# Attention and routed FFN on eight cores: full-height bf16 matmuls become pairs of 64-row matmuls in twelve of sixteen slots

**Profile.** How to read it: one execution, slowest core, us unless ns; L and a number is a source line. 1 busy time by engine, 2 the same in 40 slices (tenths; PEclk the granted TensorE clock), 3 DMA queues, 4 the chain that set the end, 5 groups by cost and what they waited for, 6 DMA issues and landing times.

```text
span 842.2 us, 17226 instructions; the slowest of 8 cores (837.8 to 842.2 us)
## 1 busy us (share of the span) xinstructions
PE 807.5 (96%) x5126; PEld 436.1 (52%) x5190; DVE 508.0 (60%) x1128; ACT 616.4 (73%) x1291; POOL 203.0 (24%) x166
## 2 busy tenths in 40 slices
PE   3899999999999999999999999999999999999998
PEld 3445444454645555464555546455554645553556
DVE  4553476666665666666566666656666665446566
ACT  3686886777777777877777787777777777778821
POOL 0000131502323050232305023230502323052430
PEclk9797999999999999999999999999999999999999
DMA  8847320131302213130211313022131301103002
GB/s 248 180 133 162 64 105 9 51 115 51 111 3 101 64 51 114 51 113 1 101 63 52 113 51 114 1 101 63 51 113 51 114 1 51 64 1 151 14 38 100
DMA packets 13319, 66.05 MB, mean 78 GB/s; under 512 B 1968, under 2 KB 3504, under 8 KB 6320
## 3 DMA queue, kind: packets, MB, share of 16 engines
q1 hardware_dynamic: 11472, 59.89, 20.4%
q0 software_dynamic: 1760, 5.08, 3.8%
HBM read 49.33 MB, written 16.78 MB: 78 GB/s over the span
## 4 chain that ended last, share of the span: by engine, by line
PE 91%; issue 3%; ACT 2%; DMA 2%; DVE 1%; SPq 0%; ACTq 0%; DVEq 0%
PE ps_x L558 16%; PE ps_o L600 13%; PE ps_m L575 13%; PE ps_o L598 13%; PE ps_m L699 13%; PE ps_m L669 7%; PE ps_m L651 6%; PE ps_m L633 4%; DMA s_E<-wq 2%; PE ps_m L704 2%; ACT s_E L1548 1%; PE ps_m L615 1%; PE ps_o L749 1%; PE ps_m L718 0%; ACT s_wq L1636 0%
## 5 line engine op out<-in xcount | busy, mean ns | idle before, releaser
L1548 ACT ACTIVATE s_E<-ps_x 128x1024 bf16<-128x1024 f32 x512 | 520.8, 1022 | 166.2 <-PE ps_x L560 165.0
L600 PE MATMUL ps_o<-s_E,s_vs 128*128 128x512 bf16 x512 | 194.0, 379 | 4.6 <-issue 2.9
L598 PE MATMUL ps_o<-s_E,s_vs 128*128 128x512 bf16 x464 | 176.9, 381 | 0.9 <-DVE s_vs L1041 0.9
L699 PE MATMUL ps_m<-s_h,s_wwt 128*128 128x256 bf16 x960 | 121.5, 273 | 0.1
L575 PE MATMUL ps_m<-s_wv,s_h1T 128*128 128x512 bf16 x497 | 118.8, 379 | 2.6 <-issue 2.1
L482 POOL TENSOR_TENSOR s_xsq<-s_x 128x1024 f32<-128x1024 f32 x15 | 28.4, 1892 | 375.8 <-DVE s_x L1229 375.8
L699 PEld LDWEIGHTS ps_m<-s_h,s_wwt 128*128 128x128 bf16 x960 | 90.4, 98 | 26.1 <-issue 13.5
L1548 ACT ACTIVATION_READ_ACCUMULATOR s_E<-ps_x 128x1 f32 x512 | 102.2, 200 | 0.0
L558 PE MATMUL ps_x<-s_qn,s_kn 64*128 64x512 bf16 x256 | 99.9, 390 | 1.6 <-ACT s_qn L1613 0.8
L558 PE MATMUL ps_x<-s_qn,s_ks 64*128 64x512 bf16 x256 | 97.1, 379 | 4.1 <-ACT s_E L1548 3.7
L560 PE MATMUL ps_x<-s_qn,s_ks 64*128 64x512 bf16 x256 | 100.0, 391 | 0.0
(11 more groups left out here) (144 smaller groups left out, 1022.4 us busy)
## 6 DMA issues: line engine op xcount, KB each, us to landing
s_x<-xt SPq DMA_DIRECT2D x15, 1024.0 KB, 6.0
y<-s_x SPq DMA_DIRECT2D x15, 1024.0 KB, 4.2
s_xg<-xn SPq DMA_DIRECT2D x14, 1024.0 KB, 5.0
s_ks<-s_kn SPq DMA_DIRECT2D x30, 128.0 KB, 3.7
s_wwt<-wk SPq DMA_DIRECT2D x2, 1024.0 KB, 11.3
s_E<-wq SPq DMA_DIRECT2D x2, 1024.0 KB, 19.4
s_wv<-wv POOLq DMA_DIRECT2D x2, 1024.0 KB, 11.7
s_wwt<-wwt POOLq DMA_DIRECT2D x1, 2048.0 KB, 19.4
```

The source lines that it names most:

```text
L598: e.matmul(ps_o[:, 0:512], w, et[:, 0:512], start=(i % 16 == 0), stop=(i % 16 == 15))
L600: e.matmul(ps_o[:, 512:1024], w, et[:, 512:1024], start=(i % 16 == 0), stop=(i % 16 == 15)).then_inc(p_o, 1)
L699: e.matmul(out[:, o * 256:(o + 1) * 256], wwt[:, w0:w0 + 128], h2[:, d * 256:(d + 1) * 256], start=(d == 0), stop=False)
L1548: e.activation(etile(g), ps_x[g % 2][:], AF.Exp, bias=0.0, scale=SCALE, accum_out=spart[b % 2][:, i:i + 1]).then_inc(a_e, 1)
```

**Starting point.**

| what | value |
|---|---|
| median time | 843.01 us |
| the profiled execution: its time | 843.78 us |
| its span on the slowest core (core 6) | 842.2 us |
| spans of the eight cores | 837.8 to 842.2 us |
| granted TensorE clock, mean of a core | 0.988 to 0.996 of full speed |
| PE (TensorE matmul) busy | 807.5 us, 96% |
| PEld (weight loads) busy | 436.1 us, 52% |
| DVE (VectorE) busy | 508.0 us, 60% |
| ACT (ScalarE) busy | 616.4 us, 73% |
| POOL (GpSimd) busy | 203.0 us, 24% |
| share of the chain that ended last | PE 91%, issue 3%, ACT 2%, DMA 2%, DVE 1% |
| mean record of a 128-row matmul of 512 columns, output (L598, L600) | 381 and 379 ns |
| mean record of a 128-row matmul of 256 columns, FFN (L699) | 273 ns |

**Task.**

```python
# x: (16, 2048, 1024); H = 8 heads, K = 64, value width 128 per head
def attn(x, Mq, Mk, Mv):
    q = (x @ Mq).reshape(B, H, C, K)
    k = (x @ Mk).reshape(B, H, C, K)
    v = (x @ Mv).reshape(B, H, C, -1)      # a plain reshape: a head is 256 tokens x all columns
    scores = einsum('bhik,bhjk->bhij', q, k) * SCALE
    w = softmax(scores, axis=2)            # over i
    return einsum('bhij,bhjv->bhiv', w, v).reshape(B, C, -1)

def ffn(x, W, Wp, bp, sim, temp, Wd*, Wu*):
    base = x @ W.T
    proj = l2norm(x @ Wp.T + bp)
    lw = softmax(proj @ l2norm(sim) * exp(min(temp, CLAMP_MAX)))
    ret = where(arange(4) == argmax(lw), lw, 0)   # top-1 gate
    return base + sum_e ret_e * ((x @ Wd_e.T) @ Wu_e.T)   # ranks 1, 2, 4, 8

x = x + attn(layernorm(x), ...)
x = x + ffn(layernorm(x), ...)
```

**Change tried.** In slots 3 to 14 every bf16 matmul over 128 rows, except the two of the gates, is split into a matmul over rows 0 to 63 (LOW) and one over rows 64 to 127 (HIGH). The two halves that are issued side by side belong to different results on different banks: first LOW adds to bank A while HIGH adds to bank B, and after an exchange LOW adds to B and HIGH to A. Between the two, TensorE waits on a semaphore (p_low, or p_o for the attention output) which says that the part before is finished, as both halves of the array may not write to one bank at once. The number of columns streamed per slot stays the same, the number of matmul and weight-load instructions for this work doubles. Keys, queries and FFN do their pair of results in three parts, values, projection in two; the attention output exchanges every eight steps. Scores are now issued singly or in twos and threes, and the orders of TensorE, VectorE and ScalarE are rewritten. The statistics (L615) and means (L718), which are f32, and the gates (L682, L683) stay 128 rows high. `queries_rows` is as `keys_rows` with the query weights, `project_rows` as `values_rows` with the router's weights of 286 columns.

```diff
...
+ROWS = range(3, NBLK - 1)
+ROW_TURNS = ("K0", "K1", "ST", "Q0", "Q1", "V0", "V1", "N", "P0",
+             "P1", "V2", "V3", "G", "F0", "F1", "F2", "F3")
+PAIRS = ("keys 0", "keys 1", "queries 0", "queries 1", "values 0 0",
+         "project 0", "values 1 0", "ffn 0 0", "ffn 0 1", "ffn 2 0",
+         "ffn 2 1")
...
+def halves(b):
+
+    if b + 1 not in ROWS:
+        return [(i, cross) for i in range(32) for cross in range(2)]
+    order = []
+    for first in range(0, 32, 8):
+        for i0, cross in ((0, 0), (0, 1), (4, 1), (4, 0)):
+            order += [(first + i0 + i, cross) for i in range(4)]
+    return order
...
+def read_counts():
+
+    done = {}
+    for b in range(NBLK):
+        for n, (i, cross) in enumerate(halves(b)):
+            done[32 * b + i] = 64 * b + n + 1
+    return done
...
+    PARTS = [[(o, d) for o in row for d in range(DT)] for row in ((0,), (0, 1), (1,))]
+    LOW, HIGH = slice(0, 64), slice(64, 128)
...
+        def turned(t, name):
+            return len(PAIRS) * (t - ROWS[0]) + PAIRS.index(name) + 1
...
             def scores(b, pair):
-
...
+            def score(b, first, count):
+
+                if not is_block(b):
+                    return
+                if first == 0:
...
+                for i in range(first, first + count):
...
-                             ).then_inc(p_o, 1)
+                             ).then_inc(p_o, 2)
...
+            def output_rows(t, first, count):
+
+                b = t - 1
+                order = halves(b)
+                for n in range(first, first + count):
+                    i, cross = order[n]
+                    g, c = 32 * b + i, i % 16
+                    if n % 32 == 0:
+                        e.wait_ge(d_xo, 4 * b + n // 16)
+                    elif cross != order[n - 1][1]:
+                        e.wait_ge(p_o, 64 * b + n)
+                    if i < 16 and i % 4 == 0:
+                        e.wait_ge(d_vs, 4 * b + i // 4 + 1)
+                    e.wait_ge(a_e, g + 1)
+                    w = vs[c // 8][:, (c % 8) * 128:(c % 8 + 1) * 128]
+                    for half, r in ((cross, LOW), (1 - cross, HIGH)):
+                        cols = slice(half * 512, (half + 1) * 512)
+                        mm = e.matmul(ps_o[:, cols], w[r, :], etile(g)[r, cols],
+                                      start=(n % 32 == 0), stop=(n % 32 == 31))
+                    mm.then_inc(p_o, 1)
...
+            def keys_rows(t, part):
+                b = t + 1
+                if part == 0:
+                    wait_transposed(e, b)
+                    free_bank(e, t, "K0")
+                    free_bank(e, t, "K1")
+                else:
+                    e.wait_ge(p_low, turned(t, f"keys {part - 1}"))
+                cross = part % 2
+                for o, d in PARTS[part]:
+                    for u, r in ((cross, LOW), (1 - cross, HIGH)):
+                        w0 = u * 2048 + d * 256 + o * 128
+                        mm = e.matmul(bank(t, f"K{u}")[:, o * 256:(o + 1) * 256],
+                                      wk[r, w0:w0 + 128], h1T[b % 2][r, d, :],
+                                      start=(d == 0 and part == o),
+                                      stop=(d == DT - 1 and part == o + 1))
+                mm.then_inc(p_k if part == 2 else p_low, 2 if part == 2 else 1)
...
+            def values_rows(t, tt, cross):
+                b = t + 1
+                if not cross:
+                    free_bank(e, t, f"V{2 * tt}")
+                    free_bank(e, t, f"V{2 * tt + 1}")
+                else:
+                    e.wait_ge(p_low, turned(t, f"values {tt} 0"))
+                for d in range(DT):
+                    for s, r in ((cross, LOW), (1 - cross, HIGH)):
+                        w0 = s * 4096 + d * 512
+                        mm = e.matmul(bank(t, f"V{2 * tt + s}")[:],
+                                      h1T[b % 2][r, d, tt * 128:(tt + 1) * 128],
+                                      wv[r, w0:w0 + 512],
+                                      start=(not cross and d == 0),
+                                      stop=(cross == 1 and d == DT - 1))
+                mm.then_inc(p_v if cross else p_low, 2 if cross else 1)
...
+            def ffn_rows(t, first, part):
+                if part == 0:
+                    free_bank(e, t, f"F{first}")
+                    free_bank(e, t, f"F{first + 1}")
+                    read_out(e, t, "G")
+                else:
+                    e.wait_ge(p_low, turned(t, f"ffn {first} {part - 1}"))
+                cross = part % 2
+                for o, d in PARTS[part]:
+                    for u, r in ((first + cross, LOW), (first + 1 - cross, HIGH)):
+                        w0 = d * 1024 + (2 * u + o) * 128
+                        e.matmul(bank(t, f"F{u}")[:, o * 256:(o + 1) * 256],
+                                 wwt[r, w0:w0 + 128], h2[r, d * 256:(d + 1) * 256],
+                                 start=(d == 0 and part == o),
+                                 stop=(d == DT - 1 and part == o + 1
+                                       and u == first + 1 - cross))
+                    if d == DT - 1:
+                        u = first + cross
+                        w0 = (2 * u + o) * 128
+                        mm = e.matmul(bank(t, f"F{u}")[:, o * 256:(o + 1) * 256],
+                                      wup[LOW, w0:w0 + 128], gT[LOW, :],
+                                      start=False, stop=(part == o + 1))
+                mm.then_inc(p_f if part == 2 else p_low, 2 if part == 2 else 1)
...
             def slot(t):
-                scores(t, 0)
-                keys(t, 0)
+                score(t, 0, 3)
+                keys_rows(t, 0)
+                score(t, 3, 1)
+                keys_rows(t, 1)
+                output_rows(t, 0, 2)
+                keys_rows(t, 2)
+                output_rows(t, 2, 2)
+                score(t, 4, 2)
+                output_rows(t, 4, 4)
                 statistics(t)
-                scores(t, 1)
-                output(t, 0, 2)
-                keys(t, 1)
-                scores(t, 2)
-                output(t, 2, 2)
-                queries(t, 0)
-                scores(t, 3)
-                output(t, 4, 2)
-                queries(t, 1)
-                scores(t, 4)
-                output(t, 6, 2)
-                values(t, 0)
-                scores(t, 5)
-                output(t, 8, 2)
-                values(t, 1)
-                scores(t, 6)
+                output_rows(t, 8, 4)
+                score(t, 6, 2)
+                output_rows(t, 12, 4)
+                queries_rows(t, 0)
+                output_rows(t, 16, 2)
+                score(t, 8, 2)
+                output_rows(t, 18, 2)
+                queries_rows(t, 1)
+                score(t, 10, 1)
+                queries_rows(t, 2)
+                output_rows(t, 20, 8)
+                score(t, 11, 1)
+                output_rows(t, 28, 4)
+                score(t, 12, 1)
+                values_rows(t, 0, 0)
+                score(t, 13, 2)
+                values_rows(t, 0, 1)
+                score(t, 15, 1)
+                output_rows(t, 32, 2)
+                score(t, 16, 1)
+                output_rows(t, 34, 2)
                 first_means(t)
-                output(t, 10, 3)
-                project(t, 0)
-                scores(t, 7)
-                output(t, 13, 3)
-                project(t, 1)
-                scores(t, 8)
-                values(t, 2)
-                output(t, 16, 2)
-                scores(t, 9)
-                values(t, 3)
-                output(t, 18, 2)
-                scores(t, 10)
-                output(t, 20, 5)
-                scores(t, 11)
+                output_rows(t, 36, 2)
+                score(t, 17, 1)
+                output_rows(t, 38, 2)
+                project_rows(t, 0)
+                score(t, 18, 1)
+                project_rows(t, 1)
+                output_rows(t, 40, 2)
+                score(t, 19, 1)
+                output_rows(t, 42, 2)
+                score(t, 20, 1)
+                output_rows(t, 44, 6)
+                values_rows(t, 1, 0)
+                score(t, 21, 2)
+                values_rows(t, 1, 1)
+                output_rows(t, 50, 2)
+                score(t, 23, 1)
+                output_rows(t, 52, 4)
+                score(t, 24, 1)
                 gates(t)
-                output(t, 25, 5)
-                scores(t, 12)
-                output(t, 30, 2)
-                ffn(t, 0)
-                scores(t, 13)
-                ffn(t, 1)
-                scores(t, 14)
-                ffn(t, 2)
-                scores(t, 15)
-                ffn(t, 3)
+                output_rows(t, 56, 2)
+                score(t, 25, 1)
+                ffn_rows(t, 0, 0)
+                score(t, 26, 1)
+                ffn_rows(t, 0, 1)
+                score(t, 27, 1)
+                ffn_rows(t, 0, 2)
+                output_rows(t, 58, 2)
```

(111 more changed lines are left out.)

**Effect.** Change in run time: +2.2%.

The changed kernel takes 861.13 us (median of four runs, 859.57 to 861.67) against 842.79 us before (median of four runs): a ratio of 1.0216, 95% interval 1.0199 to 1.0234.

The account below looks back on a forecast made before the run. The prediction took TensorE to bound slots 3 to 14 and summed 843 - 33 (height switches) + 9 (exchanges) + 1 (order that doesn't fit) = 820 us, 80% between 809 and 838.

Parts of the forecast that it names:

- What bounds the slots: Slots 3 to 14: TensorE bounds, busy 49.57 of 50 us at clock 1.00; ScalarE (38.69) and VectorE (32.00) have room.
- Time lost at changes between 64-row and 128-row matmuls: Slots 3 to 14: each height switch costs about 0.105 us; removing most saves 2.7 us a slot, 33 us in all.
- The price of the exchanges: About 19 places a slot where TensorE waits for its own last result: 0.04 us each, 9 us in all.
- 1 us where the new order doesn't fit: Changed slots: places where the new order doesn't fit add 1 us in all.
- The rival: Keys, queries, FFN: four instructions per 256-column pair take 0.14 us, adding 52 us, so 862 us; slower by over 0.2%: 0.11.

**Why the prediction was wrong.**

I forecast 820 us, faster; it became 861.13 us, slower by 2.2%.

**What bounds the slots: right.** TensorE did bound them, at a granted clock of 1.00 before and after.

**Time lost at changes between 64-row and 128-row matmuls: the mechanism right, the gain smaller than forecast.** The forecast read 0.105 us at each change of height from the chain and expected 33 us from their removal. After the change the chain steps from an output pair to a score and back in 0.43 and 0.22 us, without the pieces of 0.32 us that stood there before. Behind the means, which stay 128 rows high, four output matmuls still take 0.54 us instead of 0.43, with and without exchanges. With what took the gain back removed (the exchanges, the held banks and the third score at the start of a slot, most of the stall in slot 15; part of the arithmetic is left out for it), the kernel took 827.03 us, and a slot 47.33 us against 49.11 before: 21 us less in the 12 slots. Of the 12 us that are missing from 33, some 6 are a wait for exponentials that is left at the start of a slot, 0.5 us each time; the rest is open. No run kept the full height in the new order, so that these 21 us come from the height alone rests on the chain. The Trainium skill, "TensorEngine Tiling (Array Packing)", Key Properties, says that a change of tiling mode drains TensorE; the 0.32 us pieces before and their absence after agree with it.

**The price of the exchanges: the step that failed.** The forecast put 0.04 us on each of 19, 9 us in all. It did name the weight load that can't start ahead of the wait, but read no price for it from any row. With the exchanges and their waits left out, and the number and shapes of all instructions kept (one half of each contraction is then added twice), the 12 slots took 580.81 us instead of 601.38: 20.6 us, 0.09 us for each exchange.

In the changed kernel the keys' first load started at 323.22 us, 0.28 us after the start of the score's second matmul; without the wait it started with the score. The load itself is the small part of this, as its first matmul follows 0.03 us behind it: from the end of the result waited for to the load it takes 0.11 us where the code has one wait, and 0.23 and 0.33 us at the attention output's exchanges, where two and three waits stand one behind the other. One score of 0.22 us in between left 0.11 us open at the exchanges of keys, queries, router projection and FFN; two scores in between left nothing at those of the values (the matmul behind them started 0.20 us after the last, as within a run). The exchanges of the attention output cost 0.11 us behind two scores and 0.21 to 0.32 us behind one, which fits their longer way from result to load. That each further wait costs 0.1 us was not tried in a run of its own. The Trainium skill, same page, Gotcha 1: PSUM Pressure, says that different row tiles cannot access one bank at the same time and that software has to see to it, which is why the exchange needs a wait at all; no run here takes the wait away and keeps both halves on one bank.

**"1 us where the new order doesn't fit": the second step that failed, by 13 us and more.** When results come two at a time, the last two FFN results are ready together, and both spare banks are held at the very moment when the next slot's keys need both. VectorE took 1.28 us to read them. In the kernel before, one bank was read out under the last FFN result's matmuls. The new order covered this with three scores, of which the third started 1.35 us after the second as it waited for ScalarE, which the forecast had called no limit: it isn't one on average (38 of 50 us busy), but only two score results fit in PSUM, and three scores in a row run into it. From the last FFN matmul to the first of the next keys it took 2.30 us, against 0.75 us before. Moving the third score behind the first keys gave 4.1 us; letting VectorE add only 16 of the 512 columns of the last two FFN results as well, so that both banks come free earlier, gave another 9.9 us: 14.0 us for the start of the slots.

**The handover to the unchanged slot 15: not seen at all, 6 us.** The change ends a block's attention outputs later in its slot, so GpSimd's sums start later (4.6 us before the last changed slot's store instead of 9.1 us). The next changed slot asks for them late enough; slot 15 asks right after its first scores. Its statistics started 5.25 us after the last score, and the clock then stood at its lower level, 1.2 GHz, for 6.8 us. With the statistics and the norm of slot 15 moved behind more scores the rest of the kernel took 83.7 to 86.7 us on the eight cores instead of 87.1 to 87.9, against 81.9 before (core 6). Of the 6 us, 2 stay open.

**The rival: its direction came, its mechanism didn't.** The forecast's other side was 862 us by the rate of instructions. Eight pairs of 256 columns took 0.87 us, the same as eight full-height matmuls, so nothing of the 861 us is due to it; that the times agree is chance. The 862 us also leave out the 10 us that the forecast itself adds for exchanges and the new order; with them its sum is 872.

The main cause, then: a gain smaller than forecast (the slots 21 us shorter with the losses removed, against 33) was more than used up by what pairing two results costs here, 20.6 us at exchanges whose waits hold back the weight loads behind them and 14.0 us at slot starts where both spare banks are still being read, together 33.4 us where 10 us were forecast; 6 us more came from a stall in a slot that wasn't changed. The terms that were off (12 us of gain missing, 12 for the exchanges, 13 for the start of a slot, 6 for the handover) make 43 us, against 41 between 820 and 861; the two losses in the slots overlap by 1 us.

**What to carry to other kernels.**

A wait in TensorE's order has to be covered for the last result *and* for the way from that result to the first weight load behind the wait: here that way took 0.11 us with one wait and 0.33 us with three, so that 0.22 us of other work left 0.11 us open and 0.43 us left none at the values' exchanges. If the further waits are what lengthens the way (no run shows it alone), a wait that was fulfilled long before belongs ahead of the one that holds. Whoever makes results two at a time needs a place for two more, or other work for as long as both are read out; count the banks at the seam between two rounds, not in the middle. And when a loop's order moves, follow the late results into the first stage behind the loop, which may ask for them earlier than the loop does.

**What the runs showed of the hardware that I had not expected.**

- Pairs of 64-row matmuls of 256 columns, with two loads and two matmuls to a pair, run at the pitch of one full-height matmul: 0.87 us for eight in both kernels.
- From the result that a wait holds for to the weight load behind it, 0.11 us pass with one wait in the code, 0.23 us with two and 0.33 us with three, though the others were fulfilled long before.
- Short idle time of TensorE has an aftermath. In and after the 5.25 us before the statistics the clock was at 0.50 for 6.8 us (six cores; 3.4 us on two); in the run with statistics and norm moved, one program had it at 0.50 for 6.8 us on four cores, for 3.4 us on one and not at all on three, and on none of them were two matmuls at the start of slot 15 further apart than 1.97 us; the cores with 6.8 us took 2 to 3 us longer for the rest of the kernel than those with none. The Trainium skill, "TensorE: Matmul & The Clock Gate", Part 1, tells of a clock that is halved after idleness; the trace agrees.
- A granted clock of 0.81 occurs as well. In the run with the third score moved, cores 4 and 5 had 0.81 from about 5 us after the 0.50 stretch to the end, and cores 6 and 7 of the same die kept 1.00 (core 4 and core 6, same window):

```profile
790.00:840.00 50.00, 49.91 (x264) 25.22 (x263) 28.01 (x51) 26.23 (x63) 18.21 (x15) 0.81 0.05 22
```

```profile
790.00:840.00 50.00, 47.84 (x321) 30.31 (x324) 33.68 (x59) 22.39 (x52) 17.23 (x13) 1.00 0.06 24
```

  It cost 10 us (spans of 865.1 and 863.3 against 851.5 and 854.2 us). The same page of the Trainium skill, Part 1, names a peak-current limiter at 13/16 of the clock, 0.8125, for a whole die; the level agrees, that it takes a whole die does not in this run. What sets it off was not tried.
